# Issuing half of the layout DMAs of the last attention from POOL's queue instead of SyncE's

## The chip, the cores and the metric

The kernel runs on one core of a Trainium2 chip. It is one program with five instruction streams (TensorE, called PE; VectorE, DVE; ScalarE, ACT; GpSimd, POOL; SyncE, SP) that meet at semaphores. The metric is device time in microseconds of one execution; lower is better. The time before is the median of three runs.

## The reference

The reference is an eight-layer hybrid model on an input of 8 sequences x 512 tokens x 128 features. Each layer adds its result to `x` after a layer norm. Seven of the eight layers are not touched. The one that matters here is the last attention (`_L1_attn_b_ref`): 16 heads of width 64, and a small network over heads between the raw scores and the softmax:

```python
scores = einsum('bhid,bhjd->bhij', q, k) * scale
kerple = -p * log1p(a * dist)
combined = concatenate([scores transposed to (i, j, h), kerple likewise], axis=-1)
hdn = gelu(dot(combined, w1) + b1)            # 32 inputs (16 heads twice) -> 32
refined = dot(hdn, w2) + b2                   # -> 16 heads
scores = scores + kerple + refined            # then causal mask, softmax, times v
```

For every pair (i, j) the 16 scores of all heads go through this network, so the heads have to lie along the contraction axis.

## The kernel before

The eight sequences run one after the other in a loop on every engine; nothing of sequence b+1 starts before b has ended, apart from the load of its input. Within a sequence the layers run one after the other.

In the last attention the 512 query rows are worked on in four blocks of 128 (`ib` = 0 to 3). Block `ib` sees 128*(ib+1) key columns. PE computes the raw scores head by head (`scores`, L1383), with the 128 query rows on the partitions, and ACT copies them to SBUF (L644, semaphore `e_evac`). The network over heads needs another layout: heads and 8 query rows together on the 128 partitions (16 heads x 8 rows), one such tile for each of 16 row groups `g`. DMAs make this layout. For each group one DMA reads 8 partitions x 16 heads x `width(ib, g)` columns and writes 128 partitions x `width` columns; all 16 are issued by SP at L363, in the order of `g`. `width` is 128*ib + 32*(g//4 + 1) columns of f32, so a row has 128 to 512 bytes in block 0 and 1,664 to 2,048 bytes in block 3. The groups complete on four semaphores `e_dma[0..3]`, four groups each. The twelve DMAs with g >= 4 write where the attention of the block before still reads its values, so at g = 4 SP waits for them: `e_vp` in block 0, and `e_pv` (the end of the times-values matmuls, L1447) in the later ones.

PE then runs the network over heads: `mix(n)` (L1403) waits for the `e_dma` of its four groups, two of them ahead; DVE adds the table (`hidden`, L1008), ACT applies gelu (L656), PE multiplies back (L1419), and DVE adds the result to the tile and takes the row maximum (L1022, `e_fin`). That last step needs the tile with the bias table already added, which is POOL's part (L486, `e_fk`). DVE's order is `hidden(0)`, `hidden(1)`, final add of 0, `hidden(2)`, final add of 1 and so on, so a late bias add of group 0 holds up `hidden(2)`, and PE's `mix(4)` behind it.

POOL's stream in a block is: ahead of groups 0, 4 and 8 it zeroes the unused columns of four tiles (L482), then for each group it waits for `mix` (`e_m1`) and adds the bias. It has nothing else between the blocks. Elsewhere in a sequence, in the causal attention, POOL already issues DMAs: `spread` (L323) moves 24 pieces of 64 KB, 14 from SP's queue and 10 from POOL's. Each piece reads 64 partitions of 1 KB.

Of the kernel before, what the change touches and what calls it, by code (L numbers as in the profile page):

```python
# [28 lines left out]
TT = T // P  # L29
# [24 lines left out]
QROWS = P // E_HEADS  # L54
STEP = 32
TABLE = T + STEP
GROUPS = P // QROWS
# [27 lines left out]
def build(nc, x, w_a, w_f, w_b, w_c, w_d, w_e, w_proj, rows, out, last=8):  # L85
# [3 lines left out]
    with ctx:  # L89
# [4 lines left out]
        def sem(name):  # L94
            return ctx.enter_context(nc.semaphore(name))
# [114 lines left out]
        sequence_go = sem("sequence_go")  # L210
        x_loaded = sem("x_loaded")
        b_spread_pool = sem("b_spread_pool")
        out_stored = sem("out_stored")
        setup_act = sem("setup_act")
        setup_dve = sem("setup_dve")
# [45 lines left out]
        e_vp, e_vs, e_sc, e_evac = seq_sem("e_vp"), seq_sem("e_vs"), seq_sem("e_sc"), seq_sem("e_evac")  # L261
        e_dma = [seq_sem(f"e_dma{q}") for q in range(4)]
# [4 lines left out]
        e_tp, e_ptc, e_pv, e_div = seq_sem("e_tp"), seq_sem("e_ptc"), seq_sem("e_pv"), seq_sem("e_div")  # L267
# [13 lines left out]
        def width(ib, g):  # L281

            return P * ib + STEP * (g // 4 + 1)
# [13 lines left out]
        def raw_scores(ib):  # L297

            return REGIONS[ib % 2].rearrange("p (h j) -> p h j", h=E_HEADS)
# [5 lines left out]
        def mixed(ib, g, lo, hi):  # L305


            at = T * (4 * (3 - g // 4) + g % 4)
            return REGIONS[(ib + 1) % 2][:, at + lo:at + hi]
# [19 lines left out]
        @block.sync  # L329
        def _(sp):  # L330
            def load_x(b):
                sp.dma_start(x_in, x[bass.ds(b, 1)].rearrange("o (t p) d -> p (o t) d", p=P)).then_inc(x_loaded, 16)

            def sequence(b, load_next):

                sp.dma_start(proj, w_proj[:, :]).then_inc(e_w, 16)
                if last >= 3:


                    sp.wait_ge(b_ones, 1)  # L340
                    for which, part, prod in SPREAD:
                        sp.wait_ge(b_split, 3 * which + part + 1)
                        spread(sp, 0, which, part, prod).then_inc(b_spread_even, 16)
                    for which, part, prod in SPREAD[POOL_SPREADS:]:
                        spread(sp, 1, which, part, prod).then_inc(b_spread_odd, 16)

                    for ib in range(TT):
                        sp.wait_ge(b_mTs, ib + 1)
                        for a in range(2):
                            at = 64 * a + B_ROWS  # L350
                            sp.dma_start(b_qs[at:at + 3, :, P * ib:P * (ib + 1)],
                                         b_maxT[24 * a:24 * a + 24, ib % 2, :]).then_inc(b_mrows[ib % 2], 16)
                if last >= 7:
                    for ib in range(TT):

                        sp.wait_ge(e_evac, 16 * (ib + 1))
                        for g in range(GROUPS):
                            if g == 4 and ib == 0:
                                sp.wait_ge(e_vp, 8)
                            if g == 4 and ib:  # L360
                                sp.wait_ge(e_pv, 2 * ib)
                            n = width(ib, g)
                            sp.dma_start(mixed(ib, g, 0, n),  # L363
                                         raw_scores(ib)[QROWS * g:QROWS * (g + 1), :, 0:n]).then_inc(e_dma[g // 4], 16)
                if last >= 7:

                    sp.wait_ge(front_done, 4)
                    for s in cleared_early:
                        sp.sem_clear(s)
                    sp.wait_ge(e_pv, 2 * TT)  # L370
                    sp.wait_ge(e_w, 16)
                else:
                    sp.wait_ge(x_done, 1)
                if load_next:
                    load_x(b + 1)
                sp.wait_ge(x_done, 1)
                sp.dma_start(out[bass.ds(b, 1)].rearrange("o (t p) d -> p (o t) d", p=P), X[:, :, :]).then_inc(out_stored, 16)
                if last < 7:
                    sp.wait_ge(e_w, 16)
                sp.wait_ge(sequence_ended, 4)  # L380
                for s in cleared:
                    if last < 7 or s not in cleared_early:
                        sp.sem_clear(s)
                sp.sem_inc(sequence_go, 1)

            sp.sem_inc(out_stored, 1)
            load_x(0)
            sp.dma_start(row_tile[:, :], rows[:, :]).then_inc(rows_loaded, 16)
            for g in PARTS:
                sp.dma_start(weight_tiles[g][:, :], weights_in[g][:, :]).then_inc(w_loaded[g], 16)  # L390
            if B > 1:
                with sp.Fori(0, B - 1) as b:
                    sequence(b, True)
            sequence(B - 1, False)
            sp.wait_ge(out_stored, 16 * B + 1)


        @block.gpsimd
        def _(pool):
# [25 lines left out]
            with pool.Fori(0, B) as b:  # L425
# [35 lines left out]
                if last >= 7:  # L461
                    pool.drain().then_inc(front_done, 1)
                    ln(8)
                    for n in range(16):
                        pool.wait_ge(e_rope, n + 1)
                        dst = QT if n % 2 == 0 else KT
                        pair = tmp[:, 2 * (n % 2):2 * (n % 2) + 2, :]
                        nc.gpsimd.tensor_tensor(dst[:, n // 2, :], pair[:, 0, :], pair[:, 1, :], ALU.add).then_inc(e_add, 1)  # L468
                    for ib in range(TT):
                        for g in range(GROUPS):  # L470
                            n = GROUPS * ib + g
                            w = width(ib, g)
                            if g % 4 == 0 and g < 12:

                                if g == 0 and ib:
                                    pool.wait_ge(e_dma[3], 64 * ib)
                                if g == 4 and ib == 0:
                                    pool.wait_ge(e_vp, 8)
                                if g == 4 and ib:
                                    pool.wait_ge(e_pv, 2 * ib)  # L480
                                for g4 in range(g, g + 4):
                                    ins = nc.gpsimd.memset(mixed(ib, g4, w, P * (ib + 1)), 0.0)  # L482
                                ins.then_inc(e_zero, 1)
                            pool.wait_ge(e_m1, n + 1)
                            f = mixed(ib, g, 0, w)
                            nc.gpsimd.tensor_tensor(f, f, e_bias_table[:, table_at(ib, g):table_at(ib, g) + w],  # L486
                                                    ALU.add).then_inc(e_fk, 1)
# [592 lines left out]
        def _(pe):  # L1080
# [267 lines left out]
                    if tt % 2:  # L1348
                        ins.then_inc(y_psum, 1)

            def mixed_attention():
                feature_layout(7, XN)
                pe.wait_ge(xT_ready, 16)
                pe.wait_ge(e_w, 16)
# [36 lines left out]
                for ib in range(TT):  # L1391
                    def mix(n):

                        g = n % GROUPS
                        pe.wait_ge(e_dma[g // 4], 64 * (ib + 1))
                        if g == 0 and ib:
                            pe.wait_ge(e_x, ib)
                        if n >= 2:
                            pe.wait_ge(e_hadd, n - 1)
                        f = mixed(ib, g, 0, width(ib, g))  # L1400
                        for half in range(2):
                            rows_of = slice(64 * half, 64 * half + 64)
                            ins = mm(PS[:, 2 + 2 * (n % 2) + half, 0:width(ib, g)],  # L1403
                                     W["e_mix_scores"][rows_of, P * half:P * (half + 1)], f[rows_of, :], start=True, stop=True)
                        ins.then_inc(e_m1, 1)
# [3 lines left out]
                    for g in range(GROUPS):  # L1409
                        n = GROUPS * ib + g  # L1410
# [47 lines left out]
            with pe.Fori(0, B) as b:  # L1458
                linear_attention()
                if last >= 2:  # L1460
                    mixture(0, 2)
                if last >= 3:
                    causal_attention(b)
                if last >= 4:
                    mixture(1, 4)
                if last >= 5:
                    phase_memory()
                if last >= 6:
                    adapted_linear(6)
                if last >= 7:  # L1470
                    pe.drain().then_inc(front_done, 1)
                    mixed_attention()
                if last >= 8:
                    adapted_linear(8)
                pe.drain().then_inc(sequence_ended, 1)
                pe.wait_ge(sequence_go, b + 1)
# [134 lines left out]
```

## Time and profile before

| | us |
|---|---|
| runs: median (lowest to highest) of 3 | 5038.55 (5036.85 to 5046.31) |
| profiled execution: its own time | 5042.45 |
| its span, first to last instruction | 5040.6 |
| PE busy / DVE / ACT / POOL (share of the span) | 75% / 47% / 34% / 19% |
| chain that ended last: SP's DMA issues at L363 | 9% |
| mean granted TensorE clock | 0.79 of full speed |

The profile is of one execution. The eight sequences repeat one pattern, so most views below are of one sequence, the fourth, whose last attention runs from about 2225 to 2533 us. A time such as 2318.07 is in us from the start of the span. In the timelines a row may merge neighbouring instructions of one kind (x4 are the four matmul records of one `mix`), and the brackets hold the idle time ahead of it and what ended it. DMA share is the mean busy share of the core's 16 DMA engines.

### The profile page before, as it was taken

The numbers are of one execution on the slowest core, as the hardware profiler recorded it, in microseconds if no ns is written. First come the engines' busy times: TensorE is split into PE (matmuls) and PEld (weight loads), VectorE is DVE, ScalarE is ACT, GpSimd is POOL, SyncE is SP. The second block draws the span as 40 slices with busy tenths as digits, with TensorE's granted clock in tenths as the row PEclk, the third lists the DMA queues.
The fourth block names the chain that finished last, engine by engine and source line by source line (L and its number), as shares of the span: only waits on it lengthen the run. The fifth ranks groups of instructions, "written<-read, shape, count | busy, mean of one in ns | idle before, by whom it ended". The sixth has DMA issues, their size and how long they took to land.

```text
span 5040.6 us, 55976 instructions
## 1 busy us (share of the span) xinstructions
PE 3758.0 (75%) x19640; PEld 2051.0 (41%) x19664; DVE 2361.4 (47%) x6344; ACT 1703.2 (34%) x3857; POOL 980.1 (19%) x1385
## 2 busy tenths in 40 slices
PE   4778767787677876678766787667876688766877
PEld 2434344343443434434344343443444434434334
DVE  3454534635346353464434644346443454444553
ACT  1224422245122441224412244123441235313353
POOL 1032210322103111032110321103211042110411
PEclk8777877779777797787867778678796787867888
DMA  2101200012000110002100021000210001100011
GB/s 91 14 0 30 42 26 14 0 33 39 26 14 0 39 34 26 14 1 41 31 26 14 1 41 31 26 14 1 41 33 24 14 6 36 33 27 10 6 36 33
DMA packets 94033, 121.90 MB, mean 24 GB/s; under 512 B 22049, under 2 KB 86561, under 8 KB 92322
## 3 DMA queue, kind: packets, MB, share of 16 engines
q1 hardware_dynamic: 89890, 112.72, 10.3%
q0 software_dynamic: 3840, 5.27, 0.6%
q8 instruction: 174, 2.85, 0.2%
q14 instruction: 129, 1.06, 0.1%
HBM read 31.57 MB, written 2.10 MB: 7 GB/s over the span
## 4 chain that ended last, share of the span: by engine, by line
PE 47%; DVE 13%; issue 12%; SPq 10%; ACT 8%; DMA 6%; POOL 3%; POOLq 0%; DVEq 0%; ACTq 0%
SPq L363 9%; PE banks L1403 4%; PE banks L1383 3%; PE banks L1419 3%; PE banks L1447 3%; PE banks L1195 3%; PE banks L1362 2%; PE banks L1363 2%; DMA arena<-mixed_scores 2%; PE banks L1189 2%; DMA e_values<-arena 2%; DMA mixed_scores<-arena 2%; PE banks L1248 2%; PE banks L1236 1%; PE banks L1104 1%
## 5 line engine op out<-in xcount | busy, mean ns | idle before, releaser
L656 ACT ACTIVATE e_hidden<-e_hidden 128x448 f32<-128x448 f32 (+15 forms) x512 | 334.8, 657 | 674.5 <-DVE e_hidden L1008 674.4
L416 POOL TENSOR_TENSOR rstd<-var_plus_eps,constants 128x4 f32<-128x4 f32 x80 | 81.5, 1019 | 2085.9 <-DVE var_plus_eps L766 2085.9
L1008 DVE TENSOR_TENSOR e_hidden<-banks,e_hidden_table 128x448 f32<-128x448 f32 (+15 forms) x512 | 367.7, 721 | 160.6 <-PE banks L1403 159.2
L1419 PE MATMUL banks<-e_hidden,weights_e 128*64 128x32 f32 (+15 forms) x2048 | 407.1, 485 | 45.1 <-ACT e_hidden L656 45.1
L486 POOL TENSOR_TENSOR arena<-arena,weights_e 128x160 f32<-128x160 f32 (+7 forms) x256 | 199.3, 780 | 844.2 <-PE banks L1403 844.2
L1403 PE MATMUL banks<-arena,weights_e 64*128 64x256 f32 (+7 forms) x1024 | 254.1, 584 | 126.2 <-DMA arena<-mixed_scores 118.1
L1104 PE MATMUL banks<-weights_a,x_normed 128*128 128x128 f32 x256 | 78.5, 454 | 285.4 <-DVE x_normed L770 285.4
L1048 DVE TENSOR_TENSOR x<-banks,x 128x128 f32<-128x128 f32 x32 | 9.3, 292 | 587.3 <-PE banks L1454 587.3
L905 DVE TENSOR_REDUCE row_max<-banks 128x1 f32<-128x512 f32 (+3 forms) x512 | 215.0, 485 | 129.7 <-PE banks L1221 127.1
L1219 PE MATMUL banks<-e_values,mixed_scores 128*128 128x128 bf16 (+3 forms) x488 | 149.0, 323 | 158.3 <-DMA e_values<-arena 150.4
L529 ACT ACTIVATE x_normed_feature<-banks 128x256 f32<-128x256 f32 x144 | 53.1, 380 | 620.4 <-PE banks L1104 613.5
L590 ACT ACTIVATE arena<-banks 128x512 f32<-128x512 f32 (+3 forms) x512 | 213.2, 438 | 134.2 <-PE banks L1238 122.7
L486 POOL TENSOR_TENSOR mixed_scores<-mixed_scores,weights_e 128x32 f32<-128x32 f32 (+7 forms) x256 | 141.2, 554 | 579.3 <-PE banks L1403 579.3
L1403 PE MATMUL banks<-mixed_scores,weights_e 64*128 64x128 f32 (+7 forms) x1024 | 203.5, 488 | 64.0 <-DMA mixed_scores<-arena 50.5
L1419 PEld LDWEIGHTS banks<-e_hidden,weights_e 128*64 128x64 f32 x2048 | 119.9, 161 | 295.8 <-ACT e_hidden L656 168.6
L1022 DVE CUSTOM_DVE_ANT_0 arena<-banks,arena 128x160 f32<-128x160 f32 (+7 forms) x256 | 130.1, 508 | 229.3 <-PE banks L1419 223.9
L1383 PE MATMUL banks<-arena 64*128 64x384 f32 (+3 forms) x1024 | 215.5, 547 | 25.0 <-POOL arena L468 8.8
L1435 PE MATMUL banks<-weights_a,arena 128*128 128x128 f32 x768 | 153.4, 353 | 85.6 <-DVE arena L1037 53.6
L1403 PEld LDWEIGHTS banks<-arena,weights_e 64*128 64x128 f32 x1024 | 95.2, 220 | 272.3 <-DMA arena<-mixed_scores 143.8
L786 DVE TENSOR_TENSOR x<-banks,x 128x256 f32<-128x256 f32 x96 | 40.7, 424 | 313.0 <-PE banks L1196 162.0
L468 POOL TENSOR_TENSOR arena<-tmp 128x512 f32<-128x512 f32 x128 | 162.6, 1270 | 116.6 <-DVE tmp L998 116.6
L1022 DVE CUSTOM_DVE_ANT_0 mixed_scores<-banks,mixed_scores 128x32 f32<-128x32 f32 (+7 forms) x256 | 95.9, 375 | 180.6 <-PE banks L1419 163.6
(280 smaller groups left out, 7960.5 us busy)
## 6 DMA issues: line engine op xcount, KB each, us to landing
mixed_scores<-w_proj_dram SPq DMA_DIRECT2D x8, 2560.0 KB, 10.0
arena<-mixed_scores SPq DMA_DIRECT2D x32, 256.0 KB
arena<-mixed_scores SPq DMA_DIRECT2D x32, 240.0 KB
arena<-mixed_scores SPq DMA_DIRECT2D x32, 224.0 KB
arena<-mixed_scores SPq DMA_DIRECT2D x32, 208.0 KB
mixed_scores<-arena SPq DMA_DIRECT2D x32, 192.0 KB
mixed_scores<-arena SPq DMA_DIRECT2D x32, 176.0 KB
mixed_scores<-arena SPq DMA_DIRECT2D x80, 64.0 KB
```

Of the source, the lines that this page charges most:

```text
L363: sp.dma_start(mixed(ib, g, 0, n), raw_scores(ib)[QROWS * g:QROWS * (g + 1), :, 0:n]).then_inc(e_dma[g // 4], 16)
L468: nc.gpsimd.tensor_tensor(dst[:, n // 2, :], pair[:, 0, :], pair[:, 1, :], ALU.add).then_inc(e_add, 1)
L486: nc.gpsimd.tensor_tensor(f, f, e_bias_table[:, table_at(ib, g):table_at(ib, g) + w], ALU.add).then_inc(e_fk, 1)
L590: A(b_pT[:, n % 8, 0:w], PS[:, 4 + n % 2, 0:w], ACT.Exp, scale=B_SCALE).then_inc(b_exp, 1)
L656: A(hid, hid, ACT.Gelu).then_inc(e_gelu, 1)
L905: V_.tensor_reduce(mx[:, h:h + 1], PS[:, n % 3, 0:P * (ib + 1)], AX.X, ALU.max).then_inc(b_max, 1)
L1008: V_.tensor_tensor(e_hidden[:, n % 2, :, 0:w], PS[:, k:k + 2, 0:w], e_hidden_table[:, :, at:at + w], ALU.add).then_inc(e_hadd, 1)
L1022: V_.tensor_tensor_reduce(out=f, in0=PS[:, 6 + n % 2, 0:w], in1=f, scale=1.0, scalar=-3e38, op0=ALU.add, op1=ALU.max, accum_out=mx[:, g:g ...
L1383: mm(PS[:, score_bank(h), 0:w], QT[at:at + 64, h // 2, P * ib:P * (ib + 1)], KT[at:at + 64, h // 2, 0:w], start=True, stop=True).then_inc( ...
L1403: ins = mm(PS[:, 2 + 2 * (n % 2) + half, 0:width(ib, g)], W["e_mix_scores"][rows_of, P * half:P * (half + 1)], f[rows_of, :], start=True, ...
L1419: ins = mm(PS[at:at + 64, 6 + n % 2, 0:width(ib, g)], W["e_mix_back"][:, P * half + at:P * half + at + 64], e_hidden[:, n % 2, half, 0:wid ...
L1435: ins = nc.tensor.transpose(PS[:, 2 + k % 4, P * g4:P * (g4 + 1)], mixed(ib, 4 * gq + g4, P * jb, P * (jb + 1)), ident)
```

## The change

The sixteen layout DMAs of a block are divided by the parity of the group. SP issues g = 0, 2, ..., 14; POOL issues g = 1, 3, ..., 15, ahead of the block's zeroing and bias adds in its stream. POOL waits for what SP waits for: `e_evac` at the head and `e_vp` or `e_pv` at its first group with g >= 4 (g = 5). POOL's completions count on four new semaphores `e_dma_pool`, which are not cleared between sequences, so PE's wait has a term in the sequence number. `mix` waits for both halves. POOL's wait ahead of its first zeroing counts only SP's half now.

```diff
+        e_dma_pool = [sem(f"e_dma_pool{q}") for q in range(4)]
...
                         sp.wait_ge(e_evac, 16 * (ib + 1))
-                        for g in range(GROUPS):
+                        for g in range(0, GROUPS, 2):
...
                     for ib in range(TT):
+                        pool.wait_ge(e_evac, 16 * (ib + 1))
+                        for g in range(1, GROUPS, 2):
+                            if g == 5 and ib == 0:
+                                pool.wait_ge(e_vp, 8)
+                            if g == 5 and ib:
+                                pool.wait_ge(e_pv, 2 * ib)
+                            n = width(ib, g)
+                            pool.dma_start(mixed(ib, g, 0, n),
+                                           raw_scores(ib)[QROWS * g:QROWS * (g + 1), :, 0:n]).then_inc(e_dma_pool[g // 4], 16)
                         for g in range(GROUPS):
...
-                                    pool.wait_ge(e_dma[3], 64 * ib)
+                                    pool.wait_ge(e_dma[3], 32 * ib)
...
-            def mixed_attention():
+            def mixed_attention(b):
...
-                        pe.wait_ge(e_dma[g // 4], 64 * (ib + 1))
+                        pe.wait_ge(e_dma[g // 4], 32 * (ib + 1))
+                        pe.wait_ge(e_dma_pool[g // 4], b * (32 * TT) + 32 * (ib + 1))
...
-                    mixed_attention()
+                    mixed_attention(b)
```

## Rows read from the trace of the kernel before

**Rows 1.** The head of the page.
```profile
span 5040.6 us, 55976 instructions
```

**Rows 2.** What PE waited for, fourth sequence's last attention: us, times, longest.
```profile
PE banks L1403 <- DMA arena<-mixed_scores: 15.1, 6, 4.4
...
PE banks L1403 <- DMA mixed_scores<-arena: 6.4, 5, 1.7
```

**Rows 3.** PE in order of time, same stretch: start, us, [idle before, releaser].
```profile
2264.69 6.54 PE L1368 MATMUL banks<-mixed_scores,x_normed_feature 128*128 128x512 f32 x12
...
2275.60 0.69 PE L1403 MATMUL banks<-mixed_scores,weights_e 64*128 64x64 f32 x4 [0.76 <-DMA mixed_scores<-arena]
...
2318.07 1.01 PE L1403 MATMUL banks<-arena,weights_e 64*128 64x192 f32 x4 [1.72 <-DMA arena<-mixed_scores]
...
2370.76 1.24 PE L1403 MATMUL banks<-mixed_scores,weights_e 64*128 64x288 f32 x8 [1.74 <-DMA mixed_scores<-arena]
...
2377.89 0.81 PE L1403 MATMUL banks<-mixed_scores,weights_e 64*128 64x320 f32 x4 [1.18 <-DMA mixed_scores<-arena]
...
2382.31 0.81 PE L1403 MATMUL banks<-mixed_scores,weights_e 64*128 64x320 f32 x4
...
2394.44 0.92 PE L1403 MATMUL banks<-mixed_scores,weights_e 64*128 64x384 f32 x4 [1.04 <-DMA mixed_scores<-arena]
...
2403.61 0.87 PE L1419 MATMUL banks<-e_hidden,weights_e 128*64 128x384 f32 x4 [0.92 <-ACT e_hidden L656]
...
2438.73 2.05 PE L1454 MATMUL banks<-weights_e,tmp 128*128 128x128 f32 x16
2443.55 4.16 PE L1403 MATMUL banks<-arena,weights_e 64*128 64x416 f32 x12 [2.77 <-DMA arena<-mixed_scores]
...
2478.26 2.08 PE L1403 MATMUL banks<-arena,weights_e 64*128 64x512 f32 x4 [2.03 <-DMA arena<-mixed_scores]
...
2483.95 1.13 PE L1403 MATMUL banks<-arena,weights_e 64*128 64x512 f32 x4
...
2486.16 1.13 PE L1403 MATMUL banks<-arena,weights_e 64*128 64x512 f32 x4
...
2489.11 1.08 PE L1419 MATMUL banks<-e_hidden,weights_e 128*64 128x512 f32 x4 [0.81 <-ACT e_hidden L656]
```

**Rows 4.** The issues of line L363 in block 0 and block 3: ns min/median/max.
```profile
L363 SPq DMA_DIRECT2D mixed_scores<-arena x16: 597/598/858, 2265.3 to 2278.5; - x16
...
L363 SPq DMA_DIRECT2D arena<-mixed_scores x16: 597/2984/3792, 2429.1 to 2468.9; - x16
```

**Rows 5.** DMA queues, 2425 to 2480 us (block 3): packets, MB, share of 16 engines.
```profile
q1 hardware_dynamic: 2176, 3.80, 37.2%
```

**Rows 6.** DMA queues, 780 to 812 us (the spread of the causal attention).
```profile
DMA packets 1488, 1.58 MB, mean 49 GB/s; under 512 B 432, under 2 KB 1328, under 8 KB 1488
...
q0 software_dynamic: 480, 0.66, 11.9%
```

**Rows 7.** Busy time by stage; the last three columns: PEclk, DMA share, GB/s.
```profile
789.00:796.00 7.00, 0.90 (x5) 0.59 (x4) 4.58 (x8) 0.60 (x1) 4.38 (x8) 0.72 0.71 116
...
2441.00:2478.00 37.00, 25.20 (x88) 6.82 (x88) 19.20 (x36) 10.41 (x11) 12.33 (x20) 0.86 0.43 83
...
2318.00:2330.00 12.00, 11.93 (x54) 5.50 (x56) 5.42 (x20) 2.67 (x5) 3.53 (x11) 0.50 0.37 76
```

**Rows 8.** The DMAs that POOL issues at line L323: ns min/median/max.
```profile
L323 POOL DMA_DIRECT2D mixed_scores<-arena x48: 565/565/771, 156.5 to 4534.9; - x48
```

**Rows 9.** DVE's final add of group 0 in blocks 0 and 3, in order of time.
```profile
2273.96 0.19 DVE L1022 CUSTOM_DVE_ANT_0 mixed_scores<-banks,mixed_scores 128x32 f32<-128x32 f32 x1 [1.14 <-PE banks L1419]
...
2448.61 0.59 DVE L1022 CUSTOM_DVE_ANT_0 arena<-banks,arena 128x416 f32<-128x416 f32 x1 [1.33 <-PE banks L1419]
```

**Rows 10.** POOL: zeroing ahead of a block's group 0, and a bias add of block 3.
```profile
2337.37 0.54 POOL L482 MEMSET mixed_scores<- 128x96 f32 x4
...
2444.92 0.92 POOL L486 TENSOR_TENSOR arena<-arena,weights_e 128x416 f32<-128x416 f32 x1 [43.09 <-PE banks L1403]
```

## Prediction

> **What bounds the kernel now.** I read the page first: the chain that ended last goes through SP's issues at L363, so the last attention has stretches in which the layout DMAs set the pace. Then the waits of PE in one last attention: eleven waits for these DMAs, 15.1 + 6.4 = 21.5 us [rows 2]. Eight sequences make 172 us, 3.4% of the span [rows 1]; a gain well above that would need another source. PE's timeline says where they lie: 0.76 us in block 0, 1.72 in block 1 (beside one of 1.3 ahead of it), four in block 2 and four in block 3, one ahead of each quarter of the groups [rows 3]. The reader should see that the quarters of a late block come at an even beat: in block 3 from 2443.55 to 2478.26, three quarters in 34.7 us, 11.57 each; in block 2 from 2370.76 to 2394.44, 7.9 each [rows 3]. Compute wants a group every 2.2 us in block 3 (2483.95 to 2486.16) and every 1.5 in block 2 (2377.89 to 2382.31, three steps) [rows 3], so 8.4 and 6.2 a quarter if I take 2.1 and 1.55 over all widths. The transfers are the slower side there.
>
> Is the beat SP's issuing or the moving of bytes? In block 0 an issue takes 0.60 us, in block 3 2.98 [rows 4], with the same number of descriptors. Short rows go at SP's own pace; long ones hold SP until the queue has drained. In block 3 the 16 DMAs travel as 2176 packets [rows 5], 136 each: 128 rows and 8 more, which I read as one completion on each of 8 engines. The DMA share stands at 0.43 through that stretch, with 83 GB/s [rows 7]: about half of 16 engines, nearly full. So SP's DMAs of this shape use 8 engines, and more of them in flight cannot help.
>
> What does POOL's queue do? Both queues work in the spread of the causal attention. There POOL's 10 DMAs are 480 packets [rows 6]. Packets of 2 KB and over number 1488 - 1328 = 160, 16 for each POOL DMA, while SP's rows there have 1 KB: so a POOL DMA of 64 KB goes as 16 packets of 4 KB, most simply one for each of 16 engines. While both queues are busy the share is 0.71, above one half, at 116 GB/s [rows 7]. That is the case for the change: POOL's half can use engines that SP's leave idle.
>
> **The change part by part.** *Transfers.* I count in units: the time an engine of SP's eight takes for one row. A quarter is 64 units on each (4 DMAs x 128 rows / 8), so 11.57 / 64 = 0.181 us in block 3 and 7.9 / 64 = 0.123 in block 2. After the change a quarter puts 32 units of SP's and 16 of POOL's (2 x 128 / 16) on these eight: 48 for 64. The first quarter, issued before the g >= 4 wait, lands 16 units sooner: 2.9 us in block 3 (2440.65) and 2.0 in block 2 (2368.8). PE is free by then, at 2443.55 - 2.77 = 2440.78 and 2370.76 - 1.74 = 2369.0 [rows 3]. The other twelve DMAs are 96 + 48 = 144 units for 192. Their order depends on how an engine shares itself. With equal turns SP's first 32 units take 64, so quarter 1 keeps its old distance from quarter 0; POOL's 48 are through at 96, quarter 2 is complete at 112 and quarter 3 at 144. If an engine kept the order of issue, the marks would be 48, 96, 144; if it took two of POOL's for one of SP's, 80, 112, 144. I take equal turns, the middle; no row decides it.
>
> Block 3 by equal turns: quarter 1 at 2440.65 + 11.57 = 2452.2, quarter 2 at 2460.95, just after the compute of quarter 1 (2460.6), quarter 3 at 2466.7, hidden. From 2461.0 compute runs through: 8.4, then three steps of 2.21, then the tail 2490.19 - 2486.16 = 4.0 [rows 3]: end at 2480.0 for 2490.2. Gain 10.2 us; 13.2 by issue order, 7.7 by two to one. Block 2: quarter 1 at 2376.7, the others in time; 2 x 6.2 and the old last quarter, 2404.48 - 2394.44 = 10.04 [rows 3]: end at 2399.1. Gain 5.3; 7.0 and 3.4.
>
> *POOL's issuing.* POOL now has two issues ahead of the g >= 4 wait, hidden by PE's attention work, and six behind it, in front of its first zeroing and bias add. POOL's issue took 0.565 us with 64 rows [rows 8]; for 128 rows the bounds are that (if it is fixed) and twice, 1.13. No row tells which; I take the middle, 0.85, so six are 5.1 us. Behind them: zeroing 0.54, formerly done in the idle time of the block before, and an add of 0.24 (estimated from 0.92 at 416 columns) to 0.92 [rows 10]. The cover is the time until DVE's final add of group 0 wants the tile; past it, `hidden(2)` and `mix(4)` are late. Block 0: the wait ends at 2264.69 + 6.54 = 2271.23 [rows 3], DVE's add stood at 2273.96 [rows 9]; 5.1 + 0.78 ends 3.15 late, of which 0.76 falls into the old wait for quarter 1. Loss 2.4 (0.7 to 4.1). Block 3: from 2438.73 [rows 3] to 2448.61 [rows 9] are 9.9 us, less 2.8 since `mix(0)` comes earlier, less 1.5 of zeroing and add: 5.6 for 5.1, covered. The two blocks between, read the same way, have 4.5 (block 1) and 5.0 (block 2): covered in block 2, 0.6 late in block 1, so of the 1.72 waited there [rows 3] about 1.0 is gained (-0.6 to 1.7).
>
> *The rest.* SP has 8 issues instead of 16 and queues nothing behind them in the layer. The extra wait of PE is on its sequencer and ends with the DMA; its price is in the marks above. The changed count in the wait of POOL is met long before, since `e_m1` of the block passed only with all DMAs landed. No data is moved more or less.
>
> *Sum.* -2.4 + 1.0 + 5.3 + 10.2 = 14.1 us a sequence, 113 for eight. The profiled execution took 5042.45 in all, 1.85 more than its span; less 113 that is 4930. The median of the runs is 3.9 lower: 4926. All low prices together (0.565, issue order) give 21.2 us, 4869; all high ones 6.3, 4988.
>
> **The rivals.** *A, no new bandwidth: slower.* POOL's DMAs may be slowed by the same ends they read and write, so that both queues together move no more than the 83 GB/s of now [rows 7]. Then the beats of blocks 2 and 3 stay and only the late bias add of block 0 is left: +2.4 us x 8 = 19, 5058. It decides where the joint rate stays at 83 or less. Against it stands the 116 GB/s of both queues; for it, that the spread has shorter rows and another shape. The Trainium skill ("DMA: Bandwidth & Descriptors", section "Rules for kernel authors") holds this view: spreading DMAs over issuing engines does not raise bandwidth, as all run on the same 16 engines, and saves issue time only. By that rule the time would be this rival's; the share of 0.71 against 0.43 speaks against it here.
>
> *B, POOL is held like SP.* If POOL's issue is held until its queue has drained, it costs what SP's costs: 0.60 us in block 0, 2.98 in block 3 [rows 4], about 1.2 and 1.8 between. The six issues put off `mix(4)`: block 0 loses 0.9 and block 1 1.0, block 2 still gains 1.3 and block 3 3.0. Sum 2.4, 19 in all: 5019. A tenth of a microsecond more on each issue and nothing is gained. For it: SP behaves so. Against it: POOL's 565 ns was the median and nearly the minimum with ten in a row [rows 8].
>
> *C, the transfers vanish under compute.* If POOL's half moves nearly apart from SP's, all 21.5 us go, and the stretches at the lower clock behind the waits shorten: 12 us of block 1 ran at a granted 0.50, 1.2 GHz, right after such a wait [rows 7], worth perhaps 4. Less 0.7 in block 0, 24.8 x 8 = 198: 4840.
>
> **How the numbers follow.** Forecast 0.68, A 0.12, B 0.10, C 0.10. The time is the forecast's, 4926, its own range 4869 to 4988. The range, 4840 to 5030, takes in B's centre and the near half of C and leaves out A, the far half of C and B's upper end, 0.20. This measurement can tell about 0.2%, 10 us, from no change. Faster: forecast, C and a little under half of B, 0.82; same 0.05, from B; slower 0.13, from A and B's upper end.
>
> **What would show it.** In the profile after: SP's and POOL's queues with half the bytes each; in blocks 2 and 3 a DMA share of 0.6 or more and over 110 GB/s; POOL's issues at 0.57 to 1.13 us each in all blocks; waits for DMA at `mix(4)` still there and at quarters 2 and 3 gone; DVE waiting for POOL at group 0 of block 0. Wrong: a share near 0.45 (A), POOL issues of 2 to 3 us in block 3 (B), or POOL's transfers that land much later than SP's of the same quarter, so that `mix` waits for POOL's half alone.

## The result: faster by 0.75%, a third of the forecast

The changed kernel took 4999.9 us, the median of four runs (4997.3 to 5007.9), beside 5037.7 for the kernel before on the same chip: a ratio of 0.9925, 95% interval 0.9908 to 0.9942. That is 38 us less, where 113 were forecast. The sign was right and the time lies inside the stated range, but the sum missed by a factor of three. One of the six runs of the kernel called mixed pace below took 6191 us, in a slower state, and is left out of its figures.

The page after the change: the head, and the two DMA queues that carry the layout (packets, MB, share of 16 engines).

```profile
span 4995.5 us, 56040 instructions
...
q1 hardware_dynamic: 55074, 77.06, 6.5%
q0 software_dynamic: 24832, 41.07, 6.1%
```

The span answers to [rows 1]: 45.1 us less. POOL's queue now has 41 MB, half of the layout beside what it had.

What PE waited for in the same sequence's last attention, as in [rows 2]:

```profile
PE banks L1414 <- DMA arena<-mixed_scores: 12.7, 4, 9.5
...
PE banks L1414 <- DMA mixed_scores<-arena: 5.7, 2, 5.1
```

Eleven waits became six, but 21.5 us became only 18.4: the longest went from 4.4 to 9.5 us. PE's timeline in blocks 2 and 3 says which one that is (start, us, idle before; `mix` is L1414 now):

```profile
2348.49 1.24 PE L1414 MATMUL banks<-mixed_scores,weights_e 64*128 64x288 f32 x8 [0.58 <-DMA mixed_scores<-arena]
...
2358.04 1.44 PE L1414 MATMUL banks<-mixed_scores,weights_e 64*128 64x320 f32 x4 [5.12 <-DMA mixed_scores<-arena]
...
2419.93 1.67 PE L1414 MATMUL banks<-arena,weights_e 64*128 64x416 f32 x8 [1.31 <-DMA arena<-mixed_scores]
...
2435.18 1.86 PE L1414 MATMUL banks<-arena,weights_e 64*128 64x448 f32 x4 [9.50 <-DMA arena<-mixed_scores]
...
2445.66 1.07 PE L1414 MATMUL banks<-arena,weights_e 64*128 64x480 f32 x4
...
2453.61 1.13 PE L1414 MATMUL banks<-arena,weights_e 64*128 64x512 f32 x4
```

Quarter 0 comes sooner, though by half of what was forecast: its wait in block 3 is 1.31 us, where 2.77 stood and none was expected. Quarters 2 and 3 (480 and 512 columns) start with no wait at all, as forecast. Quarter 1 of block 3 starts 2435.18 - 2419.93 = 15.3 us behind quarter 0, where it was 11. Everything that the later quarters win is first spent there.

The busy time of block 3 (last three columns: PEclk, DMA share, GB/s), to be held against [rows 7]:

```profile
2419.00:2433.00 14.00, 5.23 (x24) 1.72 (x24) 5.31 (x9) 3.59 (x4) 5.97 (x15) 0.81 0.93 132
2433.00:2446.00 13.00, 10.67 (x34) 2.92 (x36) 5.23 (x11) 2.52 (x3) 4.02 (x7) 0.67 0.32 79
```

So the bandwidth did rise: a share of 0.93 and 132 GB/s for 0.43 and 83. The bytes moved 1.6 times as fast while PE, busy 5.2 of 14 us, waited. Then the granted clock of the next stretch fell to 0.67 of full speed, its two levels mixed, where before the stretch of waits had 0.86. That is not what sets the changed kernel back: in the 32.8 us from the start of quarter 1 on, its clock is 0.86, and the paced kernel below, with a wait less than half as long, has 0.86 there too.

To compare all kernels below by block, I took from PE's timelines, for all eight sequences, the time from the last matmul ahead of `mix(0)` to the first transposing matmul behind the softmax, and the start of quarter 1 behind quarter 0. The kernels below the second row are those of the experiments. Means, us:

| kernel | block 0 | 1 | 2 | 3 | sum | quarter 1, block 2 | quarter 1, block 3 |
|---|---|---|---|---|---|---|---|
| before | 21.8 | 28.7 | 37.6 | 52.2 | 140.3 | 7.0 | 11.0 |
| after | 22.8 | 28.2 | 35.1 | 49.9 | 136.0 | 8.0 | 15.9 |
| paced | 20.8 | 24.2 | 33.6 | 44.6 | 123.3 | 7.3 | 10.3 |
| first half | 21.0 | 26.0 | 36.1 | 46.0 | 129.2 | 7.0 | 9.9 |
| all on POOL | 26.4 | 31.2 | 34.1 | 43.9 | 135.6 | 7.6 | 10.1 |
| last half | 23.5 | 31.8 | 38.2 | 49.1 | 142.5 | 10.1 | 13.8 |
| half paced | 21.4 | 26.6 | 35.6 | 47.9 | 131.4 | 7.8 | 13.6 |
| three of four, paced | 21.3 | 25.8 | 34.2 | 43.3 | 124.6 | 7.5 | 9.5 |
| mixed pace | 20.9 | 23.6 | 33.3 | 43.3 | 121.0 | 7.2 | 9.5 |

By this table the change gave -0.9, 0.4, 2.5 and 2.3 us in the four blocks, 4.3 a sequence and 34 in all. The forecast was -2.4, 1.0, 5.3 and 10.2.

Which half of quarter 1 is late? The chain of work between 2405 and 2440 us:

```profile
2416.68 0.60 SPq L364
2417.28 0.04 issue
2417.32 17.82 DMA arena<-mixed_scores
2435.13 0.04 issue
2435.18 1.86 PE banks L1414 x4
```

It is SP's g = 6, the second DMA behind the wait, which took 17.8 us to land. POOL's issues behind the same wait (start, us), then its pairs of quarters 1, 2 and 3 (first and last issue; below each, us from issue to landing, the first DMA of the pair having the smaller figure):

```profile
2416.95 3.53 POOL L478 DMA_DIRECT2D arena<-mixed_scores  x6 [8.38 <-PE banks L1458]
```

```profile
L478 POOL DMA_DIRECT2D arena<-mixed_scores x2: 592/598/604, 2416.9 to 2417.5; - x2
DMA to landing us min/median/max: 7.1/8.4/9.7
...
L478 POOL DMA_DIRECT2D arena<-mixed_scores x2: 617/623/629, 2418.1 to 2418.7; - x2
DMA to landing us min/median/max: 11.3/12.8/14.3
...
L478 POOL DMA_DIRECT2D arena<-mixed_scores x2: 639/644/650, 2419.3 to 2419.8; - x2
DMA to landing us min/median/max: 14.4/16.9/19.3
```

POOL put all six into its queue by 2420.48. Its two of quarter 1 landed at 2424.0 and 2427.3. Its two of quarter 2, issued after SP's g = 6, landed at 2429.4 and 2433.0 and the first of quarter 3 at 2433.7, all ahead of SP's g = 6 at 2435.1; only g = 15 came later, at 2439.1. So it is in all eight sequences. POOL's rows of later quarters overtook SP's rows of the quarter that PE was waiting for.

The issues themselves, block 3, SP's and POOL's (ns min/median/max):

```profile
L364 SPq DMA_DIRECT2D arena<-mixed_scores x8: 597/2224/3834, 2407.1 to 2430.0; - x8
```

```profile
L478 POOL DMA_DIRECT2D arena<-mixed_scores x8: 592/612/650, 2407.4 to 2419.8; - x8
```

POOL is not held by the load of its queue, unlike SP here and in [rows 4]. That is what lets it run ahead.

### The profile page after: what moved, and what is told of

It reads as the page before. It is cut to its first block, busy times and chain, and to the rows that moved or that the text cites. A ratio compares the mean times of both kernels' runs of the same rounds, so it can differ in the third digit from the quotient of the medians.

```text
span 4995.5 us, 56040 instructions
## 1 busy us (share of the span) xinstructions
PE 3734.0 (75%) x19664; PEld 2052.7 (41%) x19664; DVE 2360.2 (47%) x6344; ACT 1703.1 (34%) x3857; POOL 1128.7 (23%) x1641
## 4 chain that ended last, share of the span: by engine, by line
PE 53%; DVE 14%; issue 12%; DMA 8%; ACT 8%; POOL 4%; SPq 1%; POOLq 0%; DVEq 0%; ACTq 0%
PE banks L1414 7%; PE banks L1430 5%; DMA arena<-mixed_scores 4%; PE banks L1458 3%; PE banks L1393 3%; PE banks L1205 3%; PE banks L1372 2%; PE banks L1373 2%; PE banks L1199 2%; DMA e_values<-arena 2%; DMA mixed_scores<-arena 2%; PE banks L1258 2%; PE banks L1246 1%; PE banks L1114 1%; PE banks L1229 1%
## 5 line engine op out<-in xcount | busy, mean ns | idle before, releaser
L1414 PE MATMUL banks<-arena,weights_e 64*128 64x256 f32 (+7 forms) x1024 | 242.3, 557 | 118.2 <-DMA arena<-mixed_scores 105.3
L1229 PE MATMUL banks<-e_values,mixed_scores 128*128 128x512 bf16 (+3 forms) x512 | 161.5, 335 | 160.0 <-DMA e_values<-arena 152.4
L1414 PE MATMUL banks<-mixed_scores,weights_e 64*128 64x128 f32 (+7 forms) x1024 | 199.3, 478 | 60.8 <-DMA mixed_scores<-arena 30.9
L1414 PEld LDWEIGHTS banks<-arena,weights_e 64*128 64x128 f32 x1024 | 93.3, 215 | 257.5 <-issue 136.6
L456 POOL TENSOR_TENSOR arena<-arena 128x512 f32<-128x512 f32 x64 | 128.2, 2003 | 253.8 <-DVE arena L992 221.3
## 6 DMA issues: line engine op xcount, KB each, us to landing
mixed_scores<-w_proj_dram SPq DMA_DIRECT2D x8, 2560.0 KB, 10.2
```

Of the source, the lines that this page charges most:

```text
L1229: mm(PS[:, n % 3, 0:P * (ib + 1)], b_qs[:, blk, P * ib:P * (ib + 1)], b_ks[:, 8 * (h % 2) + blk, 0:P * (ib + 1)], start=True, stop=False)
L1414: ins = mm(PS[:, 2 + 2 * (n % 2) + half, 0:width(ib, g)], W["e_mix_scores"][rows_of, P * half:P * (half + 1)], f[rows_of, :], start=True, ...
```

## The experiments

The theory after the result is **overtaking**: an engine that serves both queues takes POOL's queued rows of later quarters ahead of SP's rows of quarter 1. A rival is **slow together**: every row costs more while both queues are busy, so quarter 1 is late whatever is queued behind it. All kernels differ from the changed one only in which groups POOL issues and when. The table in the diffs lists them: -1 is ahead of the bias adds, where the changed kernel has all of its own; 0 and 1 are behind the adds of that quarter. SP issues the others in order.

**Paced.** POOL has the same eight groups, but issues each later pair only when it is a quarter nearer.

```diff
-                        for g in range(1, GROUPS, 2):
...
+        POOL_ISSUES = {-1: [1, 3, 5, 7], 0: [9, 11], 1: [13, 15]}
+                        issue(-1)
+                        for g in range(GROUPS):
...
+                            if g % 4 == 3:
+                                issue(g // 4)
```

> POOL issues g = 1, 3, 5, 7 where the changed kernel does, but g = 9, 11 only after the bias adds of quarter 0 and g = 13, 15 after those of quarter 1; everything else as in the changed kernel. Overtaking (on engines that serve both queues, POOL's rows of later quarters go ahead of SP's rows of quarter 1): with nothing of a later quarter in POOL's queue, quarter 1 of block 3 starts 9 to 11 us behind quarter 0 instead of 15.9, that of block 2 at about 7 instead of 8.0, and no later quarter waits; some 6 us less in block 3 and 1 to 2 in block 2, 4930 to 4950 us. Slow together (while both queues are busy every row costs more, in whatever order): quarter 1 stays at 14 to 16 us, 4990 to 5010 us.

Measured: 4900.2 us for 5043.6 of the kernel before, ratio 0.9705 (0.9689 to 0.9722). Quarter 1 of block 3 starts at 10.3 us. PE at quarters 0 and 1 of block 3, and the landings of POOL's two DMAs of quarter 3:

```profile
2382.40 1.67 PE L1431 MATMUL banks<-arena,weights_e 64*128 64x416 f32 x8 [1.25 <-DMA arena<-mixed_scores]
...
2392.19 1.87 PE L1431 MATMUL banks<-arena,weights_e 64*128 64x448 f32 x4 [4.04 <-DMA arena<-mixed_scores]
```

```profile
L485 POOL DMA_DIRECT2D arena<-mixed_scores x2: 594/598/602, 2402.7 to 2403.3; - x2
DMA to landing us min/median/max: 7.0/7.0/7.0
```

The wait of 9.50 is one of 4.04, and the same two DMAs of quarter 3 land in 7.0 us each instead of 14.4 and 19.3, since they queue behind nothing. Slow together said 14 to 16 and is out as the cause. The time came out 30 us below the lower end of what overtaking gave: block 1 gained 4 us and block 0 another 2. POOL's first bias adds now stand behind two issues and not six; the first half below has that too, and it has 2.2 us of block 1 and 1.8 of block 0. The same kernel on another chip gave 4896.1, ratio 0.9705 (0.9687 to 0.9724).

**Half paced.**

```diff
+        POOL_ISSUES = {-1: [1, 3, 5, 7, 9, 11], 0: [13, 15]}
```

> Half the dose of pacing: POOL issues g = 1, 3, 5, 7, 9, 11 where the changed kernel does and only 13 and 15 after the adds of quarter 0. Overtaking: the start of quarter 1 in block 3 goes with the rows that POOL has queued by then: 48 units gave 10.3 us, 80 gave 15.9, so 64 units give 12.5 to 13.6 us; 4930 to 4960 us. If it were not the rows of later quarters but something else that pacing took away (say the issues ahead of the bias adds), quarter 1 would stay near 10.3 or near 15.9.

Measured: 4959.7 us, ratio 0.9830 (0.9797 to 0.9863), just at the end of what was expected; quarter 1 of block 3 at 13.6 us. One sequence:

```profile
2419.91 1.67 PE L1431 MATMUL banks<-arena,weights_e 64*128 64x416 f32 x8 [1.17 <-DMA arena<-mixed_scores]
...
2433.26 1.87 PE L1431 MATMUL banks<-arena,weights_e 64*128 64x448 f32 x4 [7.59 <-DMA arena<-mixed_scores]
```

Two, four and six of POOL's DMAs queued at the start of quarter 1 give 10.3, 13.6 and 15.9 us. The delay goes with what POOL has queued for later.

**First half.**

```diff
+        POOL_ISSUES = {-1: [1, 3, 5, 7]}
```

> POOL issues only g = 1, 3, 5, 7; SP the other twelve. Overtaking: quarter 1 of block 3 at 9 to 11 us as in the paced kernel, since POOL's queue holds nothing later; quarters 2 and 3 by SP alone at the old beat of about 11 us each in block 3, so waits there again: 4985 to 5010 us. Slow together: quarter 1 at 14 to 16 us and the old beat behind it: 5030 to 5060 us.

Measured: 4942.4 us, ratio 0.9794 (0.9777 to 0.9810), faster than either theory said, with quarter 1 at 9.9 us in block 3, as overtaking has it. SP's own rows of later quarters, queued behind g = 6 in the same queue, do not delay quarter 1. The estimate of the time took the old beat of 11 us for quarters 2 and 3, but PE starts them 9.9 and 9.6 us apart, and block 0 is shorter here too. Why SP's beat is shorter was not tried.

**All on POOL.** POOL's wait ahead of its first zeroing is on `e_m1` of the block before.

```diff
+        POOL_ISSUES = {-1: list(range(16))}
-                                    pool.wait_ge(e_dma[3], 32 * ib)
+                                    pool.wait_ge(e_m1, GROUPS * ib)
```

> POOL issues all sixteen groups, SP none; POOL's wait ahead of its first zeroing is on the mix of the block before instead. One queue, so nothing can overtake. Overtaking: a row costs an engine what it does in SP's queue alone, so a DMA of block 3 takes about 20 engine-microseconds, over 16 engines; quarter 1 within 8 us, no waits behind it, block 3 about 10 us shorter than before the change; but twelve issues of 0.61 us stand ahead of the first bias add, and blocks 0 and 1 lose 5 and 3 us; about 4965 us. Slow by nature (a row of POOL's queue costs 1.5 times one of SP's whoever else is busy): 30 engine-microseconds a DMA in block 3 as in the changed kernel, quarters at a beat of 7.6 us, hardly hidden; 4980 to 5000 us.

Measured: 4990.0 us, ratio 0.9884 (0.9867 to 0.9900). Its DMA packets and queue in 2410 to 2465 us, which holds block 3, and DVE's final add of group 0 in block 0:

```profile
DMA packets 1923, 3.85 MB, mean 70 GB/s; under 512 B 1088, under 2 KB 1184, under 8 KB 1920
...
q0 software_dynamic: 1920, 3.81, 48.1%
```

```profile
2260.70 0.19 DVE L1043 CUSTOM_DVE_ANT_0 mixed_scores<-banks,mixed_scores 128x32 f32<-128x32 f32 x1 [6.57 <-POOL mixed_scores L505]
```

48.1% of 16 engines in 55 us are 423 engine-us, 26.5 for each of 16 DMAs, where SP's take 37.2% in [rows 5], 327, or 20.5. In the changed kernel POOL's queue beside SP's took 27.7%, 30.5 for each of eight, and SP's 16.3%, 17.9 for each. Neither expected cost was met: a row of POOL's costs 1.3 times one of SP's alone when nobody is beside it, and 1.5 times beside SP's. So the units of the forecast were too small for POOL by a third, which quarter 1 at 10.1 us, for the 8 expected, shows as well. But with the DMAs issued in the order in which they are wanted, PE waits for a DMA in blocks 2 and 3 only at the first two quarters, and block 3 at 43.9 us is 8 us shorter. (Quarter 1 of block 2, 7.6 us for 7.0, waits for DVE there, behind the bias adds.) Blocks 0 and 1 lose 4.6 and 2.6 us to twelve issues ahead of the first bias add, the price foreseen.

The packets say which engines a DMA of POOL's uses. In quarters 0 to 2 a row has 1,664 to 1,920 bytes, and 1184 - 1088 = 96 packets lie between 512 bytes and 2 KB: 8 packets of one row for each of the 12 DMAs. The other 120 rows of a DMA go in 40 packets of three. That is five packets of three rows and one of one row, 16 rows, on each of 8 engines; 8 rows on each of 16 engines would go as three, three and two, and the trace has no packet of two such rows. So a DMA of this shape uses 8 engines on POOL's queue as on SP's. More than half of the 16 are busy because successive DMAs take different engines: the two of quarter 3 in the paced kernel, issued 0.6 us apart while SP had nothing under way, took 7.0 us each, and neither delayed the other.

**Last half.**

```diff
+        POOL_ISSUES = {-1: [9, 11, 13, 15]}
```

> POOL issues only g = 9, 11, 13, 15, at the same place as in the changed kernel; SP the other twelve, all of quarters 0 and 1 among them. Overtaking: quarter 1, wholly SP's, waits for rows of quarters 2 and 3 that POOL has put beside it, 64 units of SP's and 32 of POOL's: it starts 15 to 18 us behind quarter 0 in block 3, later than the 11.0 of before, and no quarter behind it waits; 5000 to 5030 us. In order of issue, or by a limit on the bytes alone: quarter 1 at 11 to 12 us, 4960 to 4990 us.

Measured: 5058.2 us, ratio 1.0033 (1.0018 to 1.0048): slower than the kernel before, though POOL moves a quarter of the layout on engines half of which were idle. One sequence's block 3:

```profile
2453.47 4.73 PE L1431 MATMUL banks<-arena,weights_e 64*128 64x416 f32 x12 [3.25 <-DMA arena<-mixed_scores]
...
2467.62 1.87 PE L1431 MATMUL banks<-arena,weights_e 64*128 64x448 f32 x4 [6.33 <-DMA arena<-mixed_scores]
```

All of quarter 1 is SP's here, and it is later than before by 2.8 us in the mean of block 3 and by 3.1 in block 2, only because POOL works on later quarters. POOL's four DMAs (first and last issue; us from issue to landing):

```profile
L485 POOL DMA_DIRECT2D arena<-mixed_scores x4: 607/612/627, 2448.8 to 2450.6; - x4
DMA to landing us min/median/max: 5.3/9.6/12.8
```

The last of them landed at 2463.4, 4 us ahead of SP's quarter 1 (3.2 to 4.8 in the eight sequences). So all of POOL's rows of later quarters passed ahead. Even so the 13.8 us lie between the two expectations (11 to 12 in order of issue, 15 to 18 by overtaking): 96 units at 0.181 would be 17.4. Part of them moved before quarter 0 was in, as POOL's first DMA landed 0.7 us behind the start of quarter 0; whether that is all of the difference is open.

**Three of four, paced, and mixed pace.** The first line is the one kernel, the second the other, with one table for each block.

```diff
+        POOL_ISSUES = {-1: [1, 2, 3, 5, 6, 7], 0: [11, 13], 1: [14, 15]}
...
+        POOL_ISSUES = [{-1: [1, 3, 5, 7], 0: [9, 11], 1: [13, 15]}] * 3 + [{-1: [1, 2, 3, 5, 6, 7], 0: [11, 13], 1: [14, 15]}]
```

> Paced as before, but POOL takes three of four groups in quarters 0, 1 and 3: g = 1, 2, 3, 5, 6, 7 up front, 11 and 13 after the adds of quarter 0, 14 and 15 after those of quarter 1; SP has 0, 4, 8, 9, 10, 12. By the units that an engine serving both queues has ahead of the end of a quarter (16 for each DMA of SP's, 8 for each of POOL's): 40 for quarter 1 instead of 48, and 40 for quarter 0, so in block 3 quarter 1 at 8.5 to 9.5 us behind quarter 0 instead of 10.3 and quarter 0 without a wait: 4875 to 4895 us. If POOL's queue is slower than units say, its three DMAs end the quarter: 10.5 us or more, 4900 to 4920 us.

> Blocks 0 to 2 as in the paced kernel, block 3 as in the one where POOL takes three of four. Block 3 took 44.6 us paced and 43.3 with three of four, so 1.4 us a sequence and 11 in all below the paced kernel: about 4890 us, a ratio lower by 0.002. If the 0.004 by which three of four came out above the paced kernel lay in block 3 after all, it comes out the same or above.

> The paced kernel once more, on the same chip as the mixed one, for the difference between them: ratio to before 0.969 to 0.972 as measured already.

Three of four: 4918.6 us, ratio 0.9745 (0.9720 to 0.9771), above the 4875 to 4895 expected. Block 3 behaved as expected, quarter 1 at 9.5 and 43.3 us in all, but quarter 0 kept its wait (1.2 us), and blocks 0 and 1 lost 2 us to the paced kernel, with one more issue behind the wait. Mixed: 4892.7 us, ratio 0.9701 (0.9683 to 0.9719), beside 0.9705 of the paced kernel on the same chip. The table has the 1.4 us of block 3, but the times do not tell the two apart. The paced kernel, 3% below the kernel before and 2.2 points below the changed one, is the simpler of the two.

## Why the prediction was right in its sign and wrong in its size

- *What bounds the kernel*: right. The waits named were DMA waits, and 17.0 of the 140.3 us a sequence went once they were mostly taken away (paced).
- *POOL's queue uses engines that SP's leave idle*: right, by another way than was read. The share of 0.93 and 132 GB/s show it. But a DMA of this shape does not spread over 16 engines, as the prediction took from the 64-partition DMAs of the spread: it takes 8, and the next one others (all on POOL). That half of them share SP's eight engines fits the landings, 7.1 and 9.7, 11.3 and 14.3, 14.4 and 19.3 us in each pair, but the traces do not name the engine of a packet. In the mean of a quarter it would leave the 16 units as they were. The gain in bandwidth rules out rival A, and with it, for this shape, the rule of the Trainium skill ("DMA: Bandwidth & Descriptors", section "Rules for kernel authors") that spreading DMAs over issuing engines saves issue time only: with each DMA on 8 engines, the paced kernel is 3% faster. In the last half, slower than before, a second queue did not help either, by order and not by bytes.
- *The first quarter lands 2.9 and 2.0 us sooner*: half right. That would have ended the wait for it. In the mean of the eight sequences it fell from 2.8 to 1.3 us in block 3 and from 1.7 to 0.5 in block 2.
- *Equal turns within an engine*: wrong, and this is the step that failed. "With equal turns SP's first 32 units take 64, so quarter 1 keeps its old distance from quarter 0", with the note that no row decides it. Quarter 1 fell back from 11.0 to 15.9 us in block 3 and from 7.0 to 8.0 in block 2. The experiments split it for block 3. With only POOL's two of quarter 1 beside SP's (paced), quarter 1 comes at 10.3 us, where 48 units of 0.181 make 8.7: 1.6 us more, which POOL's rows at 1.5 units each would give (56 units, 10.1 us). Two more of POOL's DMAs in its queue (half paced) add 3.3 us, where equal turns add 2.9. The last two, queued 6 us sooner (the changed kernel), add another 2.3 us, where equal turns add nothing, as SP's 32 units are then through. So POOL's queue got more than every other turn. The prediction had priced two of POOL's rows for one of SP's as an alternative, 80 units or 14.5 us, and that was the nearer mark; even so the 15.9 is later. The dose (10.3, 13.6, 15.9 us) and the pacing show that the queue for later quarters is the cause; how an engine shares itself is open, and units alone do not give the last half (17.4 us for 13.8). The Trainium skill ("DMA: Bandwidth & Descriptors", section "Queues, rings and completion order") says that an engine takes turns between queues by whole packets. As POOL's packets hold up to three rows and SP's one, that rule would let all six of POOL's DMAs through ahead of SP's g = 6; five were, and the last landed 4 us after it, so the trace agrees in the direction only, and no run here separates this from other ways of sharing.
- *Quarters 2 and 3 are hidden*: right, no wait in either block of the sequence shown.
- *POOL's issuing*: the mechanism was right, its size too large. An issue of 128 rows took 0.61 us, near the lower bound of 0.565 and not the 0.85 taken. DVE's final add of group 0 in block 0 waited for POOL as foreseen:

```profile
2256.26 0.19 DVE L1032 CUSTOM_DVE_ANT_0 mixed_scores<-banks,mixed_scores 128x32 f32<-128x32 f32 x1 [3.04 <-POOL mixed_scores L496]
```

  It cost 0.9 us for 2.4. Block 1 gave 0.4 for 1.0.
- *Rival B*, POOL held like SP: out, 0.65 us at most in block 3. *Rival C*, transfers hidden wholly: not reached by the change, nor by the paced kernel, whose 4900 is 60 us above it.
- *The sum*: -0.9 + 0.4 + 2.5 + 2.3 = 4.3 us a sequence for 14.1. Of the 9.8 missing, blocks 2 and 3 lost 2.8 and 7.9 and block 1 0.6, and block 0 gave 1.5 back. The 7.9 of block 3 are 4.9 at quarter 1, 1.3 at quarter 0, and 1.7 behind the start of quarter 1, where 5.7 us were gained for some 7.4.

## What to carry to other kernels

A second queue can add bandwidth where the first one's DMAs leave engines idle: look at the DMA share of the stretch, and whether it stands near one half (0.43 here). But the bytes are worth something only in the order in which they are wanted. A queue that takes every issue at once runs ahead of one that is held, so give it only what is due next, and put the later issues behind the work of the quarter before.

## What the runs showed of the hardware that was not expected

- POOL's issue of a layout DMA took 0.58 to 0.68 us in every block of the changed kernel, with rows of 128 bytes or 2 KB and any load on its queue, and up to 0.71 with all sixteen on POOL; the median with 64 rows was 0.565 [rows 8]. SP's grew from 0.60 to 3.8 us.
- A DMA of this shape, with 8 source partitions, uses 8 engines from either queue, 16 rows on each. Successive DMAs of POOL's take different engines: all on POOL, the start of block 3 had a share of 0.92 and 119 GB/s, where SP's alone had 0.43 and 83. It costs 26.5 engine-us on POOL's queue alone and 20.5 on SP's alone.
- Taking a quarter of the layout off a busy queue made the kernel 0.33% slower (0.18 to 0.48), since it was the wrong quarter.
